# Moving the scaled eviction of the keys from VectorE to ScalarE in an adaLN layer with local attention and a gated FFN

## What was changed

The function that scales k while it copies it from PSUM to SBUF moves from VectorE's list, as a tensor_scalar multiply, to ScalarE's, as an Identity activation with that scale. The semaphore that it raises is now raised by ScalarE, and the two kinds of waiters on TensorE (the unit that reuses the bank, and the scores) wait for that. In the opening ScalarE evicts k of block 0 ahead of the four position evictions, and k of block 1 behind them; in the periods it evicts k in the slot in which the unit is made. VectorE's copy `head_order(0)`, which stood between two k evictions, now stands alone.

```diff
@@ qk_unit (TensorE)
-                ps, w, lo, n, done = pd(("k", b, ot), d_k, 8 * b + ot + 1), wt[1], 0, bn + 12, p_k
+                ps, w, lo, n, done = pd(("k", b, ot), a_k, 8 * b + ot + 1), wt[1], 0, bn + 12, p_k
@@ scores (TensorE)
-            t.wait_ge(d_k, 8 * b + 8)
+            t.wait_ge(a_k, 8 * b + 8)
@@ VectorE
-        def k_evict(b, ot):
-            n = BLK[b][1] + 12
-            v.wait_ge(p_k, 8 * b + ot + 1)
-            if ot == 0 and b >= 2:
-                v.wait_ge(p_sc, 4 * b - 4)
-            v.tensor_scalar(out=kb[b % 2][:, CW * ot:CW * ot + n], in0=BANK[("k", b, ot)][:, 0:n],
-                            scalar1=K_SCALE, scalar2=None, op0=ALU.mult).then_inc(d_k, 1)
...
-        for i in range(8):
-            k_evict(0, i)
         v.wait_ge(p_rel, 1)
         v.tensor_copy(out=cRK[:], in_=BANK["relk"][:, 0:200]).then_inc(d_rel, 1)
-        for i in range(8):
-            k_evict(1, i)
-            if i == HO_AT:
-                head_order(0)
+        head_order(0)

         for s in range(NSLOT):
             u = FILL[s]
-            if u is not None and u[0] == "k":
-                k_evict(u[1], u[2])
-            elif u is not None and u[0] == "po":
+            if u is not None and u[0] == "po":
                 post(u[1], u[2])
@@ ScalarE
+        def k_evict(b, ot):
+            n = BLK[b][1] + 12
+            a.wait_ge(p_k, 8 * b + ot + 1)
+            if ot == 0 and b >= 2:
+                a.wait_ge(p_sc, 4 * b - 4)
+            a.activation(out=kb[b % 2][:, CW * ot:CW * ot + n], in_=BANK[("k", b, ot)][:, 0:n],
+                         func=AF.Identity, scale=K_SCALE).then_inc(a_k, 1)
...
         for i in range(8):
             q_evict(1, i)
+        for i in range(8):
+            k_evict(0, i)
         for gn in range(4):
             bd_evict(gn)
+        for i in range(8):
+            k_evict(1, i)

         for s in range(NSLOT):
             u = FILL[s]
             if u is not None and u[0] == "q":
                 q_evict(u[1], u[2])
+            elif u is not None and u[0] == "k":
+                k_evict(u[1], u[2])
```

More of the change, by code:

```diff
@@ L180, in build_program @@
     d_tm, a_he = sem("dv_tail_mask"), sem("act_hevict")
-    d_mod, d_col, d_g0, d_wg, d_k = sem("dv_mod"), sem("dv_col"), sem("dv_gcopy"), sem("dv_wgate"), sem("dv_k")
+    d_mod, d_col, d_g0, d_wg, a_k = sem("dv_mod"), sem("dv_col"), sem("dv_gcopy"), sem("dv_wgate"), sem("act_k")
     d_sb, d_cc = sem("dv_silu_row"), sem("dv_columns")
```

## The computation

```python
mod = (silu(c) @ wmod).reshape(4, 6, 1, -1)          # sa, ca, ga, sb, cb, gb
h = layernorm(x) * (1 + ca) + sa
q = (h @ Wq.T) * (Q_SCALE * softplus(per_dim_scale)) # 8 heads of 128
k = (h @ Wk.T) * K_SCALE                             # the eviction that the change moves
v = h @ Wv.T
logits = q_blocked @ k_ctx + rel_shift(q_blocked @ rel_k)   # 12 queries see 24 keys
attn = softmax(tanh(logits / 50) * 50)
x = x + ga * ((attn @ v_ctx) @ Wpost.T)
h = layernorm(x) * (1 + cb) + sb
x = x + gb * (sigmoid(xr @ W_r.T) * (relu(xk @ W_k.T)**2 @ W_v.T))
```

## The kernel as it stood

| | before |
|---|---|
| median of 3 runs | 612.78 us (612.13 to 615.34) |
| the profiled execution: time, span of its slowest core | 614.62 us, 613.1 us |
| spans of the eight cores | 598.0 to 613.1 us |
| TensorE matmul busy (PE) | 497.5 us, 81% |
| VectorE busy (DVE) | 376.3 us, 61% |
| ScalarE busy (ACT) | 230.3 us, 38% |
| chain that ended last | PE 51%, DMA 21%, DVE 12%, issue 7%, ACT 3% |

### One profiled run, no edit

How to read it: one execution, slowest core, us unless ns; L and a number is a source line. 1 busy time by engine, 2 the same in 40 slices (tenths; PEclk the granted TensorE clock), 3 DMA queues, 4 the chain that set the end, 5 groups by cost and what they waited for, 6 DMA issues and landing times.

```text
span 613.1 us, 9744 instructions; the slowest of 8 cores (598.0 to 613.1 us)
## 1 busy us (share of the span) xinstructions
PE 497.5 (81%) x3032; PEld 274.8 (45%) x3032; DVE 376.3 (61%) x654; ACT 230.3 (38%) x486; POOL 68.0 (11%) x102
## 2 busy tenths in 40 slices
PE   1106699986757899999898699779769999999996
PEld 1103256544523555555555355435325454545452
DVE  4784003679252667579875349937188897767263
ACT  2121830214522562354436323423405454454421
POOL 4035000001201111013002110001010101010000
PEclk9999899987967899999999799989898999999999
DMA  8999993994698678686974964568726352312021
GB/s 202 338 309 158 170 162 59 262 364 139 190 250 171 195 235 243 148 297 183 274 303 81 169 201 126 177 137 216 218 60 225 74 205 53 142 20 104 1 104 38
DMA packets 64466, 107.39 MB, mean 175 GB/s; under 512 B 35936, under 2 KB 36576, under 8 KB 64416
## 3 DMA queue, kind: packets, MB, share of 16 engines
q1 hardware_dynamic: 56160, 89.59, 48.3%
q0 software_dynamic: 8256, 17.18, 15.7%
HBM read 89.62 MB, written 22.04 MB: 182 GB/s over the span
## 4 chain that ended last, share of the span: by engine, by line
PE 51%; DMA 21%; DVE 12%; issue 7%; SPq 3%; ACT 3%; POOL 1%; DVEq 1%; ACTq 0%; POOLq 0%
PE PD L335 10%; PE PD L439 7%; PE PD L415 6%; PE PAV L439 6%; PE PD L346 5%; DMA a2d<-ao 5%; DMA av<-a2d 5%; PE PSC L439 4%; PE PD L427 3%; PE PAV L427 3%; DMA wt<-wmod 2%; DMA xc<-x_in 2%; DMA wt<-wq 2%; DMA st<-wcol 2%; PE PSC L427 2%
## 5 line engine op out<-in xcount | busy, mean ns | idle before, releaser
L335 PE MATMUL PD<-h,wt 128*128 128x420 bf16 (+2 forms) x592 | 113.9, 348 | 5.4 <-ACT h L885 2.8
L415 PE MATMUL PD<-wt,av 128*128 128x512 bf16 (+1 forms) x264 | 71.4, 429 | 18.9 <-DMA av<-a2d 18.9
L335 PEld LDWEIGHTS PD<-h,wt 128*128 128x128 bf16 x592 | 57.6, 100 | 52.0 <-issue 10.5
L346 PE MATMUL PD<-wt,h 128*120 128x512 bf16 (+1 forms) x320 | 74.1, 386 | 1.5 <-DVE k L654 1.5
L1031 POOL TENSOR_TENSOR mv<-mv,c_nh 128x1 f32<-128x1 f32 (+1 forms) x34 | 30.8, 906 | 335.5 <-DVE mv L555 335.5
L654 DVE TENSOR_SCALAR k<-PD 128x420 bf16<-128x420 f32 (+1 forms) x40 | 23.8, 598 | 50.9 <-PE PD L335 50.8
L346 PEld LDWEIGHTS PD<-wt,h 128*120 128x120 bf16 (+1 forms) x320 | 41.3, 134 | 27.1 <-issue 3.5
L885 ACT ACTIVATE h<-PAV,col_sa,col_ca 128x128 bf16<-128x128 bf16 (+7 forms) x120 | 40.3, 476 | 34.3 <-PE PAV L308 34.0
L693 DVE TENSOR_TENSOR xc<-PD,xc 128x512 f32<-128x512 f32 (+1 forms) x33 | 22.5, 689 | 49.0 <-PE PD L415 47.6
L415 PEld LDWEIGHTS PD<-wt,av 128*128 128x128 bf16 (+1 forms) x264 | 27.5, 108 | 55.8 <-issue 34.3
L896 ACT CAST vt<-PD 120x512 bf16<-120x512 f32 (+1 forms) x40 | 23.5, 590 | 76.4 <-PE PD L346 70.6
(11 more groups left out here) (144 smaller groups left out, 820.1 us busy)
## 6 DMA issues: line engine op xcount, KB each, us to landing
st<-wcol SPq DMA_DIRECT2D x24, 512.0 KB, 7.5
xc<-x_in SPq DMA_DIRECT2D x17, 512.0 KB, 5.3
x2d<-xc SPq DMA_DIRECT2D x16, 512.0 KB, 5.7
out<-st SPq DMA_DIRECT2D x16, 512.0 KB, 2.7
xt<-x_in SPq DMA_DIRECT2D x15, 512.0 KB, 7.8
st<-wmod SPq DMA_DIRECT2D x12, 512.0 KB, 7.2
wt<-wcol SPq DMA_DIRECT2D x8, 512.0 KB, 13.4
st<-wpost SPq DMA_DIRECT2D x8, 512.0 KB, 9.6
```

Source lines behind the costliest of these rows:

```text
L335: m = t.matmul(out=ps[:, 0:n], lhsT=w[:, 1024 * ct + 128 * ot:1024 * ct + 128 * ot + 128], rhs=hb[b % 3][:, CW * ct + lo:CW * ct + lo + n] ...
L346: mm = t.matmul(out=ps[0:m, 0:512], lhsT=hb[b % 3][:, CW * ct + g0:CW * ct + g0 + m], rhs=wt[2][:, 1024 * ct + 512 * hf:1024 * ct + 512 * ...
L415: m = t.matmul(out=ps[0:r, 0:512], lhsT=avt[tl % 3][:, 128 * h:128 * h + r], rhs=wt[3][:, 1024 * h + 512 * hf:1024 * h + 512 * hf + 512], ...
```

## Forecast, written ahead of the run

TensorE was taken to bound the kernel where the change acts; 4 us of new waits less 3 us of gains made it about 1 us slower, 613.8 us, range 609.0 to 619.0.

## Measured

The edit cost 0.93% of the run time.

The kernel takes 617.87 us (median; 616.64 to 623.42) against 613.36 us for the kernel before, timed again beside it. Executions in which one half of the chip ran at a lower granted clock, or that lay over 1.5% above the fastest of their kernel, are left out of every ratio and mean. The ratio is 1.0093, with a 95% interval of 1.0065 to 1.0122, that is some 5.7 us; the two medians lie 4.5 us apart. The change makes the kernel slower.

A forecast was written before the change was run, and what follows sets the result against it.

The forecast's parts named there:

- the likeliest case: Whole kernel: time within 0.5% of the kernel before, chance 0.47, against 0.19 for faster and 0.34 for slower.
- The opening does not move: Opening: nothing should move, as ScalarE is free at 104.35 us before block 1's k is due and VectorE's freed time buys nothing.
- An eviction on ScalarE costs as much as one of q: All 40 moved k evictions: each takes about a q eviction's 627 ns on ScalarE, some 25 us in all.
- A transposed tile blocks ScalarE for 3.8 us, and the banks allow 4.4: Periods: eight activations of 476 ns take 3.8 us, 4.4 with a k eviction behind, against about three units, 4.4 us.
- TensorE waits 1 to 2 us in each period: Where two transposed tiles, position evictions and a softmax fall among k units, TensorE waits 1 to 2 us; 4 us over three periods.
- The 1.5 us wait on VectorE's key goes, and 1 to 2 us more is won: Periods 1 to 3: TensorE's 1.5 us wait for a k eviction goes; earlier masks and normalisations gain another 1 to 2 us.
- The sum, 1 us slower: Whole kernel: losses of 4 us less gains of 3 us make it about 1 us slower.

## Review

### Why the prediction was wrong

The forecast was 613.8 us, no change to within half a per cent. The kernel took 617.87 us, inside the range of 609 to 619, but its ratio to the kernel before, 1.0093 (1.0065 to 1.0122), lies beyond half a per cent, and the likeliest case was the wrong one.

**The main cause, as far as it is shown.** In period 1, the slots that hold the key units of block 2, ScalarE's queue holds one key eviction behind a transposed tile, and TensorE, which has three banks for these units, stands for 2.3 us on each of the eight cores. With only block 2's keys moved, the stretch around it grew from 11.4 to 13.6 us and the mean span of the cores by 2.3 us. With all moved but block 2's the stretch was 11.4 us again and the mean that of before (608.1 for 608.0 us). In the whole change the mean grew by 2.2 us, about half of the 4.0 us (ratio 1.0066) that it cost on that chip. The rest of the loss is a wider spread of the cores: the time is that of the slowest core, and with the whole change that core stands 6.7 us above the mean instead of 4.5 (5.1 if two long executions of the kernel before are counted; with the change it was 7.9 us in the first timing). The spread came with the keys of blocks 3 and 4 (7.6 us with these alone, 5.0 before).

**The opening does not move: not refuted, but a wait was missed.** With the keys of blocks 0 and 1 alone the ratio was 1.0024 (0.9991 to 1.0058), the mean of the cores 1.0 us longer (standard error 0.4). ScalarE waits for TensorE between the later key units there. But TensorE waited 0.3 to 1.2 us for a position eviction on 11 of the 32 cores profiled with these keys moved, and on none of the 56 profiled without.

**An eviction on ScalarE costs as much as one of q: a little too high.** 535 ns against the 627 ns taken, 21.1 us for 40 instead of 25. It wasn't the length of the eviction that counted.

**A transposed tile blocks ScalarE for 3.8 us, and the banks allow 4.4: the step that failed.** Both sides were mis-sized. Eight activations of 476 ns overlap and take 2.90 us together, not 3.8, so behind an ordinary tile a key eviction is done after some 3.4 us (an estimate), not 4.4. But tile 12 falls into two blocks, its eviction is sixteen activations, 4.93 us, and it began 1.2 us ahead of the end of the key unit. On the other side, between the end of a unit and the next use of its bank lie two units, not three; here they were a position unit and half an output projection, 2.1 us together, for the 4.4 us of the sum. The mean of one activation, times eight, hid the tile that has sixteen, and a bank's turns were counted as if all units were keys. The Trainium skill, Perfetto Trace Analysis, section "Matmuls", has independent matmul groups rotate through PSUM banks so that the eviction of one overlaps the matmuls of the next. The trace agrees, and shows its limit: three banks in turn covered 2.1 us here, and the eviction came 3.5 us after its unit.

**TensorE waits 1 to 2 us in each period: wrong in its distribution.** There was one wait of 2.3 us, in period 1. In periods 2 and 3 no wait on a key eviction is longer than 0.4 us. The wait has a price beyond its length, which the sum did not have: on the cores where the granted clock fell behind it (0.72 to 0.73 in the 6 us from its end) the stretch took 14.2 to 14.5 us, on those where the clock stayed at 1.00, 12.6 to 12.8. That holds for all 24 cores of the three profiled executions with block 2's keys moved. So the same 2.3 us wait costs 1.3 us in the stretch, where a later wait is shorter for it, or 3 us. Two cores of the changed kernel in those 6 us, first one that fell and then one that did not (granted clock third from the end):
```profile
229.70:235.70 6.00, 6.00 (x35) 3.47 (x36) 2.85 (x5) 0.20 (x1) 1.05 (x2) 0.72 0.51 191
225.70:231.70 6.00, 5.98 (x44) 3.56 (x45) 3.92 (x6) 1.64 (x3) 1.05 (x2) 1.00 0.55 111
```
Without the wait, on the 48 cores of the six profiled executions with block 2's keys on VectorE and the gate in its place, the stretch took at most 11.6 us. The levels are 1.2 and 2.4 GHz. The Trainium skill, TensorE: Matmul & The Clock Gate, section "What's actually happening", puts the clock down to how busy the engine has been; by that, a wait can slow the work behind it, and the trace agrees, in 14 of the 24 cores.

**The 1.5 us wait on VectorE's key goes, and 1 to 2 us more is won: right where it was looked for, and given back behind it.** With block 4's keys moved the attend behind them came 1.3 us sooner, less 0.5 us lost ahead of it. With block 3's keys moved TensorE no longer waits for VectorE ahead of the third v unit of that block: the stretch there takes 1.7 us on every core, where it took 3.1 to 3.7. Then TensorE reaches the last transposed tile and the gate of gb (the product for the last modulation row) before the modulation has landed. The stretch that holds them took 9.9 to 10.0 us on all cores before and 10.2 to 17.7 after. VectorE of the slowest core of the changed kernel waits there for a DMA, twice:
```profile
303.28 1.28 DVE L600 SCALAR_TENSOR_TENSOR acc<-st,c_s,acc 128x1024 f32<-128x1024 f32 x1 [3.61 <-DMA st<-wmod]
...
309.71 2.67 DVE L600 SCALAR_TENSOR_TENSOR acc<-st,c_s,acc 128x1024 f32<-128x1024 f32 x2 [2.88 <-DMA st<-wmod]
```
Before, the longest such wait in that place on the slowest core was this one:
```profile
298.28 1.28 DVE L600 SCALAR_TENSOR_TENSOR acc<-st,c_s,acc 128x1024 f32<-128x1024 f32 x1 [0.29 <-DMA st<-wmod]
```
In that place the longest single wait of VectorE for these loads was 0.9 us on the eight cores before, and 3.7 us on the 32 cores profiled with the keys of blocks 3 and 4 moved and the gate where it was. SyncE issues the loads behind a transposing load that waits for a store. After the change (first fence) that load followed the store's issue at 287.45 by 8.2 us, and four loads then left within 2.24 us. Before (second fence) it followed after 6.9 us, and the loads left over 4.39 us, as VectorE freed their buffers:
```profile
287.45 0.38 SPq L1170 DMA_DIRECT2D a2d<-ao  x1
295.60 1.22 SPq L1179 DMA_TRANSPOSE av<-a2d  x1
296.92 2.24 SPq L1150 DMA_DIRECT2D st<-wmod  x4
```
```profile
283.27 0.38 SPq L1171 DMA_DIRECT2D a2d<-ao  x1
290.15 1.52 SPq L1180 DMA_TRANSPOSE av<-a2d  x1
291.76 4.39 SPq L1151 DMA_DIRECT2D st<-wmod  x4
```
VectorE and TensorE were sped up, this round trip through memory was not, and which core loses there differs from one execution to the next. From the store's issue to the transposing load it took 5.2 to 7.7 us over the eight cores before and 5.5 to 8.4 us over those 32, so it varied nearly as much before. But over the 32 cores the stretch grows with it (correlation 0.74), and over the 32 cores profiled with block 3's keys still on VectorE and the gate in its place it does not (0.14). In each of the four profiled executions with the keys of blocks 3 and 4 moved and the gate in its place, the core with the longest such stretch (16.4 to 17.7 us) was the slowest of the eight.

**The sum, 1 us slower, was read on one core.** With the same delay on all cores the sum would have been near: the mean grew by 2.2 us on the chip where it was measured beside the kernel before. The time is a maximum over eight cores, and here the gain turned into an uneven wait: with the keys of blocks 3 and 4 alone the mean stayed (608.1 for 608.0 us) and the time grew, by a ratio of 1.0038 (1.0010 to 1.0065). Nothing in the prediction stood for that.

**What stays open.** That the waits at and around the gate make the spread is argued from the traces and not shown by an experiment: with the gate four slots later and the keys of blocks 3 and 4 moved, the ratio was 1.0014 (0.9976 to 1.0051) and the slowest core still 7.3 us above the mean, but TensorE still waited up to 3.0 us for the last normalised tile, behind the same modulation. The parts don't add up on the slowest core either: block 3 alone 1.0026, block 4 alone 0.9946, both 1.0038; the intervals are some 0.3% wide to each side, and three chips were used. Why block 4 alone gains more than the 0.8 us that its stretches show is not known; with two long executions of each kernel counted that the ratio leaves out, its gain is some 2 us and not 3.3, all of it in the mean of the cores.

### What to carry to other kernels

Before work goes to the idler engine, look in that engine's queue for the longest single piece that can stand ahead of each moved item, and set it against what the other engine does until it needs the buffer, unit by unit and not by the mean; 38% busy said nothing of the 4.9 us piece. Move only what has no such piece near it: of this change only the last block's keys were worth moving (0.9946, some 2 to 3 us), and there the attend behind them came 1.3 us sooner. And where the time is that of the slowest of several cores, look at the spans of all of them, since a gain ahead of a DMA that can't follow comes back as spread.

### What the runs showed of the hardware

The same wait of TensorE, 2.3 us on every core, was followed by a lower granted clock on 14 of 24 cores and not on the other 10; where it fell, the stretch took some 1.6 us longer (14.2 to 14.5 us against 12.6 to 12.8).

In the changed kernel an Identity activation with a constant scale took ScalarE 536 ns over 420 columns; with the scale read from a buffer it took 601 ns over 408 columns and 673 ns over 420. Eight activations of 128 columns, 476 ns each in the mean, took 2.90 us together.

In the four kernels with the keys of blocks 3 and 4 moved and the gate in its place, the spans of neighbouring cores (0 and 1, 2 and 3, 4 and 5, 6 and 7) moved against each other within an execution: their correlation was -0.51 to -0.68, against -0.20 to 0.18 for the kernel before on the three chips. No run shows the cause.
